# Attention's first pass: row maxima of two heads in one instruction, with the score banks split anew

## The edit

An A item now covers two heads: two matmuls into two neighbouring banks. Off the diagonal one reduce over both banks writes two maxima; on the diagonal the two masked instructions stay, and the pair's banks come free together after the second. A has two such pairs (banks 0 to 3), B has banks 4 and 5. The plan counts an A item with both heads' columns, so that the order of A and B items changes too.

```diff
--- before.py
+++ after.py
@@ -29,7 +29,7 @@
 
 NB = TOP_K * T // P + E - 1
 NU = B * NG
-NA, NBK = 3, 3
+NA, NBK = 2, 2
 
 TERMS = [(0, 0), (0, 1), (1, 0), (1, 1), (0, 2), (2, 0)]
 KR = len(TERMS) * HD
@@ -129,9 +129,9 @@
     for n, (un, c) in enumerate(chunks):
         for i in range(CT):
             n_keys = (c * CT + i + 1) * P
-            for j in range(G):
+            for j in range(0, G, 2):
                 for u in range(c + 1):
-                    a_items.append((min(CH, n_keys - CH * u), ("A", n, un, c, i, j, u)))
+                    a_items.append((2 * min(CH, n_keys - CH * u), ("A", n, un, c, i, j, u)))
         size.append(sum(w for w, x in a_items if x[1] == n))
         last = (c + 1) * CT - 1
         for kt in range(last + 1):
@@ -783,7 +783,7 @@
 
                     if at_b >= PS:
                         act.wait_ge(s_pv, at_b // G - 1)
-                    nc.scalar.activation(probs[:, at_b % PS, d * P:], psum[:, NA + at_b % NBK, 0:CH - d * P], ACT.Exp,
+                    nc.scalar.activation(probs[:, at_b % PS, d * P:], psum[:, 2 * NA + at_b % NBK, 0:CH - d * P], ACT.Exp,
                                          scale=float(HD) ** -0.5).then_inc(s_e, 1)
                     at_b += 1
                 if item[0] == "PV":
@@ -922,12 +922,12 @@
 
                     if at_a >= NA:
                         pe.wait_ge(s_ar, at_a - NA + 1)
-                    bank = at_a % NA
                     k0 = CH * u
                     w = min(CH, (qt + 1) * P - k0)
-                    ins = nc.tensor.matmul(psum[:, bank, 0:w], stack_q[g][0:KR, j, qt * P:(qt + 1) * P],
-                                           stack_k[g][0:KR, j, k0:k0 + w], start=True, stop=True)
-                    ins.then_inc(s_a, 1)
+                    for q in range(2):
+                        ins = nc.tensor.matmul(psum[:, 2 * (at_a % NA) + q, 0:w], stack_q[g][0:KR, j + q, qt * P:(qt + 1) * P],
+                                               stack_k[g][0:KR, j + q, k0:k0 + w], start=True, stop=True)
+                        ins.then_inc(s_a, 1)
                     at_a += 1
                 if item[0] == "B":
                     _, n, un, c, kt, j = item
@@ -941,7 +941,7 @@
 
                     if at_b >= NBK:
                         pe.wait_ge(s_e, at_b - NBK + 1)
-                    bank = NA + at_b % NBK
+                    bank = 2 * NA + at_b % NBK
                     diagonal = kt >= c * CT
                     ins = nc.tensor.matmul(psum[:, bank, 0:CH - d * P], stack_k[g][0:KM, j, kt * P:(kt + 1) * P],
                                            stack_q[g][0:KM, j, c * CH + d * P:(c + 1) * CH], start=True, stop=not diagonal)
@@ -1236,12 +1236,16 @@
                 if item[0] == "A":
                     _, n, un, c, i, j, u = item
                     w = min(CH, (c * CT + i + 1) * P - CH * u)
-                    dve.wait_ge(s_a, at_a + 1)
-                    scores, top_of = psum[:, at_a % NA, 0:w], m_raw[:, n % 2, u, i, j:j + 1]
+                    pair = 2 * (at_a % NA)
                     if u == c:
-                        ins = nc.vector.tensor_tensor_reduce(scores, scores, cbf("mask")[:, CH - w:], 1.0, NEG, ALU.add, ALU.max, top_of)
+                        for q in range(2):
+
+                            dve.wait_ge(s_a, 2 * at_a + q + 1)
+                            scores, top_of = psum[:, pair + q, 0:w], m_raw[:, n % 2, u, i, j + q:j + q + 1]
+                            ins = nc.vector.tensor_tensor_reduce(scores, scores, cbf("mask")[:, CH - w:], 1.0, NEG, ALU.add, ALU.max, top_of)
                     else:
-                        ins = nc.vector.tensor_reduce(top_of, scores, AX.X, ALU.max)
+                        dve.wait_ge(s_a, 2 * at_a + 2)
+                        ins = nc.vector.tensor_reduce(m_raw[:, n % 2, u, i, j:j + 2], psum[:, pair:pair + 2, 0:w], AX.X, ALU.max)
                     ins.then_inc(s_ar, 1)
                     at_a += 1
                 if item[0] == "NP":
```

## The program it belongs to

```python
def _L0_attn_ref(x, ...):
    ...
    scores = jnp.einsum('bhqd,bhkd->bhqk', Q, K) * scale
    causal = jnp.triu(jnp.ones((s, s), dtype=bool), k=1)
    scores = jnp.where(causal[None, None], -jnp.inf, scores)
    attn = jax.nn.softmax(scores, axis=-1)
    out = jnp.einsum('bhqk,bhkd->bhqd', attn, V)
    ...
x = x + _L0_attn_ref(_layernorm(x, axis=-1), ...)
x = x + _L0_ffn_ref(_layernorm(x, axis=-1), ...)
```

## Baseline

| what | before |
| --- | --- |
| time, median of three | 1511.55 us |
| span of the profiled execution | 1524.5 us |
| TensorE (PE) busy | 1408.5 us (92%) |
| VectorE (DVE) busy | 894.5 us (59%) |
| ScalarE (ACT) busy | 508.0 us (33%) |
| line 1244, reduce, 384 times | 251.3 us, 684 ns each |
| line 1242, masked maximum, 256 times | 124.0 us, 497 ns each |
| line 786, exponential, 640 times | 303.1 us, 536 ns each |
| chain that ended last: lines 964, 946, 928 | 9%, 7%, 6% |
| chain that ended last: lines 1244, 1242 | 3%, 2% |
| window 420 to 480 us, busy: TensorE, VectorE, ScalarE | 59.04, 50.76, 41.80 us |

### Profiler output for the unedited kernel

One profiled execution on the slowest core, in us unless ns is written; L12 is line 12 of the kernel. 1 busy time (PEld: TensorE's weight loads), 2 busy tenths in 40 slices (PEclk: granted clock), 3 DMA queues, 4 the chain that ended last, 5 costly groups with the idle time before them and its releaser, 6 DMA issues.

```text
span 1524.5 us, 21932 instructions
## 1 busy us (share of the span) xinstructions
PE 1408.5 (92%) x6059; PEld 702.8 (46%) x6060; DVE 894.5 (59%) x2655; ACT 508.0 (33%) x1042; POOL 451.3 (30%) x431
## 2 busy tenths in 40 slices
PE   6997899999999999899899983799999999999996
PEld 3552223333433333455455542455555555555553
DVE  4898998888788764678687754233333333333331
ACT  4662466666676777112021121011111111111110
POOL 0000000000000000000222242677777777777771
PEclk9997999999999999999999996899999999999998
DMA  7685310310320000566677661244444444444442
GB/s 223 218 240 158 76 39 4 83 38 5 71 55 5 5 5 24 156 185 183 155 177 187 169 98 47 46 70 69 70 69 69 70 69 69 69 70 69 69 69 35
DMA packets 124855, 136.81 MB, mean 90 GB/s; under 512 B 37047, under 2 KB 86591, under 8 KB 124775
## 3 DMA queue, kind: packets, MB, share of 16 engines
q1 hardware_dynamic: 101350, 96.56, 24.5%
q0 software_dynamic: 21520, 37.84, 14.3%
q10 hardware_dynamic: 1904, 1.46, 0.3%
HBM read 87.03 MB, written 48.83 MB: 89 GB/s over the span
## 4 chain that ended last, share of the span: by engine, by line
PE 72%; DVE 13%; DMA 6%; issue 5%; ACT 2%; POOL 1%; SPq 1%; ACTq 0%; DVEq 0%; POOLq 0%
PE psum L1051 27%; PE psum L1062 14%; PE psum L964 9%; PE psum L946 7%; PE psum L928 6%; PE psum L878 3%; DVE arena L1244 3%; DVE psum L1242 2%; PE psum L1034 2%; DMA xq<-xn_rows 2%; DMA xn_rows<-xg 2%; PE psum L949 1%; DVE stats L1125 1%; PE psum L1025 1%; DMA attn_cur<-attn_rows 1%
## 5 line engine op out<-in xcount | busy, mean ns | idle before, releaser
L1051 PE MATMUL psum<-arena,xg_t 128*128 (+2 forms) x1648 | 519.3, 469 | 20.2 <-DVE xg_t L1214 19.9
L1051 PEld LDWEIGHTS psum<-arena,xg_t 128*128 128x128 f32 x1648 | 312.2, 195 | 182.1 <-issue 31.9
L786 ACT ACTIVATE arena<-psum 128x512 f32<-128x512 f32 (+3 forms) x640 | 303.1, 536 | 170.7 <-PE psum L946 84.6
L648 POOL DMA_INDIRECT table<-const,slot_i x64 | 62.3, 973 | 856.4 <-DVE slot_i L1429 750.2
L664 POOL DMA_INDIRECT xq<-xn_rows,quad_rows x284 | 271.4, 956 | 97.1 <-issue 86.5
L1062 PE MATMUL psum<-arena,act_t 128*128 (+3 forms) x618 | 282.5, 593 | 1.2 <-ACT act_t L814 0.7
L1244 DVE TENSOR_REDUCE arena<-psum 128x1 f32<-128x512 f32 x384 | 251.3, 684 | 40.2 <-PE psum L928 39.6
L928 PE MATMUL psum<-arena 96*128 96x512 bf16 (+3 forms) x640 | 217.9, 359 | 18.3 <-DVE arena L1242 9.9
L1325 DVE TENSOR_TENSOR act_sb<-psum,silu 128x352 f32<-128x352 f32 x103 | 54.0, 524 | 279.4 <-ACT silu L836 195.0
L946 PE MATMUL psum<-arena 99*128 99x512 bf16 (+3 forms) x640 | 214.3, 352 | 1.5 <-ACT arena L786 0.4
L836 ACT ACTIVATE silu<-psum 128x352 f32<-128x352 f32 x103 | 47.7, 463 | 462.8 <-PE psum L1051 419.0
(11 more groups left out here) (138 smaller groups left out, 891.7 us busy)
## 6 DMA issues: line engine op xcount, KB each, us to landing
arena<-qk_parts SPq DMA_DIRECT2D x48, 256.0 KB, 6.0
arena<-in_w SPq DMA_DIRECT2D x16, 704.0 KB
arena<-in_x SPq DMA_DIRECT2D x32, 256.0 KB, 4.3
x<-in_x SPq DMA_DIRECT2D x32, 256.0 KB
xn_rows<-xg SPq DMA_DIRECT2D x32, 256.0 KB
xq<-xn_rows SPq DMA_DIRECT2D x128, 64.0 KB
out_rows<-y_sb SPq DMA_DIRECT2D x32, 256.0 KB
qk_parts<-arena SPq DMA_DIRECT2D x16, 384.0 KB, 3.2
```

Of the source, the lines that this page charges most:

```text
L786: nc.scalar.activation(probs[:, at_b % PS, d * P:], psum[:, NA + at_b % NBK, 0:CH - d * P], ACT.Exp, scale=float(HD) ** -0.5).then_inc(s_e, 1)
L1051: i = nc.tensor.matmul(psum[:, bank + k % 2, 0:w], xg_t[:, k % 2, c, :], rhs, start=c == 0, stop=c == DC - 1)
```

## Measured

New time over old: 1.026, so slower.

The kernel after takes 1552.6 us, the median of four runs (1550.46 to 1554.9), against 1511.11 us before (also the median of four). The ratio is 1.026, with a 95% interval of 1.0238 to 1.0282. That is 41.5 us slower, and outside the predicted range.

What follows compares the result with a forecast made beforehand. The prediction took TensorE to set the pace in mid-attention, with VectorE on the chain only locally. 20 us lost in the second pass minus 6 gained on VectorE made 14 us slower: 1,525 us, range 1,504 to 1,545.

Steps and rivals of the forecast that it cites:

- TensorE sets the pace and hardly idles: Mid-attention: a step over 128 keys takes 2.84 us, of which TensorE's matmuls fill 2.75 us.
- With two banks the second pass goes round in 2.63 us: Second-pass score matmuls: cycle 0.22 + 0.99 + 0.39 + 1.03 us; a pair ahead of the value matmuls makes it 3.07.
- The 20 us put in for the second pass: Attention's second pass, third bank given up: half of the 160 steps lose 0.25 us each, 20 us in all.
- 29 us less work on VectorE take about 6 us off the end: First-pass reductions: 192 pairs save 29 us; a fifth of VectorE's work is on the chain, so about 6 us gained.
- The order of items was taken into account only through the second pass: Attention's item order: a pair ahead of the value matmuls adds 0.44 us to the second-pass cycle; no other cost counted.
- The way to the other side that was named, about 1,500 us: Attention: exponentials keep ahead with two banks, VectorE paces dense first-pass stretches, about 12 us come off; chance of faster 0.22.

## Review

### Why the prediction was wrong

The direction was right and the size wasn't: 14 us slower was forecast (20 lost in the second pass, 6 gained on VectorE), 1504 to 1545 us as the range, and 41.5 us (1552.6 us) was measured.

**The main cause.** The second pass lost one of its three PSUM banks, and its score matmuls now wait for exponentials. With that bank split alone (four and two banks, everything else as before) the kernel took 1534.08 us, against 1512.35: 22 us. The exponentials' part of the chain through attention grew from 7 to 43 us in that run and from 7 to 45 us in the changed kernel, and TensorE's weight loads for the second pass's score matmuls waited for exponentials for 113 us before, 203 in that run and 198 in the changed kernel. Halving the exponential's columns in the changed kernel brought it down to 1527.78 us, which is 25 us. The second cause is the new order of items. On top of the split it costs 13 us (1547.48 us, with a pair's banks handed back together and one reduce per bank). Putting the reduce over two banks in makes it 1552.6 us; of these last 5 us only 2 lie in attention. The shares hang on the sequence: the new order alone, with the old banks, cost 21 us (1533.34), and on top of it the split costs 14 (banks handed back in pairs).

**TensorE sets the pace and hardly idles: right.** This is why a wait put into its step came through to the end.

**With two banks the second pass goes round in 2.63 us, so a step stays near 2.84 us unless a whole pair of first-pass matmuls stands ahead of the value matmuls: this step failed.** The wait that it names is real: a step's second score matmul waits for the last exponential of the step before. But the round is longer than reckoned. Taken from the starts in the timelines, 26 of the 84 steps at full width have the two passes strictly alternating; their median is 2.80 us before and 3.10 us with two banks for the second pass, whether the first has three or four. With four and two banks the round takes 1.00 us from the value group to the score matmul behind it (0.99 was reckoned), 0.42 until its exponential starts (0.39), 1.09 for two exponentials (1.03), 0.05 until the held score matmul starts (nothing) and 0.54 from there to the next value group (0.22). The last term is the one that was mis-sized: a first-pass matmul stands there even where no pair does.

A second wait was not reckoned with at all and ends within 0.05 us of the first in these steps. A step's first score matmul needs the bank that was filled two score matmuls earlier, right behind the value matmuls. During those 0.99 us ScalarE works off the two banks it has and then waits (0.94 us in one such step), so this round trip starts afresh after each value group. It takes 1.08 us, where four matmuls in a row take 0.88.

Both waits run through all of attention. In the changed kernel the first score matmul of a step starts within 0.1 us of the end of the exponential that frees its bank in 121 of 160 steps, and the second in 106; before, with three banks, it was 1 and 37. Of the two commonest orders of its full steps, one has a pair right ahead of the value matmuls (12 steps, median 3.21 us, where 3.07 was reckoned) and one has none there (20 steps, 3.05, where 2.84 was). The 20 us put in for the second pass came close to the 22 of the split alone, but by luck: the alternating steps, for which no loss was forecast, lost too.

The Trainium skill (TensorE: Matmul & The Clock Gate, "Single matmul latency" and "Back-to-back issue gap") tells the two prices of a matmul apart: by its formulas an estimate for 512 columns is (398 + 512) / 2.4 = 379 ns for one by itself at 2.4 GHz, and 512 / 2.4 + 2.5 = 216 ns for the isolated gap between two; for a sustained stream of weight loads and matmuls it states about 131 ns. The granted clock here was 1.00 from 160 to 610 us, which is 2.4 GHz. The trace agrees with the first two, with an exponential starting 0.42 us after its score matmul (hand-over included) and 0.22 us between matmuls in a row; it doesn't agree with 131 ns.

**29 us less work on VectorE take about 6 us off the end: this didn't come.** The work did shrink: 1222 ns for two banks against 2 x 685. But with two reduces of one bank in its place, the changed kernel was no slower, 1547.48 against 1552.6 us. Of these 5 us, 2 lie in attention; the rest lies behind it, where both kernels are the same, so whether the wide reduce costs anything in this order stays open. One instruction over two banks starts in this kernel only when both are filled, and gives both back only at its end; TensorE and VectorE then hand over in pieces of 1.2 us. Where the two matmuls of a pair were set apart by one of the second pass, nearly as in the old order, this cost much: 1566.85 us, with VectorE waiting 118 us for TensorE and TensorE 69 us for VectorE in the first pass. With the old order, the same split and one reduce per bank, each bank handed back by itself, these were 87 and 20 us, and the time 1534.08 us. The Trainium skill (Perfetto Trace Analysis, "Optimizing Scalar/DVE Operations") gives both sides: larger operations can help if the engine is saturated, and "If Scalar/Vector aren't saturated, but are causing bubbles on other engines, breaking up instructions may allow work to be completed sooner." The two runs with the pair's matmuls set apart agree with the second, by 33 us; VectorE was busy for 50.76 of 60 us in mid-attention before.

**The order of items was taken into account only through the second pass: this step failed too, a term put at nothing.** With the old banks (three and three) and one reduce per bank, the new order alone took 1533.34 us, 21 us more than before. TensorE's waits for VectorE went from 53 to 86 us there, probably because two first-pass matmuls in a row want two of three banks. In the changed kernel, with four banks, that wait is 28 us, and the 21 and the 22 us don't add up to its loss. How the order costs 13 us on top of the bank split is less clear, as that run also hands a pair's banks back together. Full steps with six or more first-pass matmuls went from 16 of 3.53 us on average (old order, four and two banks) to 25 of 3.69 us (new order, one reduce per bank), while the others stayed at 3.13 and 3.12 us. So dense first-pass stretches bear most of what the full steps lost; that was read from traces, and no run isolates it.

**The way to the other side that was named, about 1,500 us, didn't come up:** the exponentials didn't keep ahead with two banks.

### What to carry to other kernels

Before taking a buffer from a loop between two engines, follow one buffer all the way round (filled, handed over, read, handed back, filled again), and set against it the work that the filling engine has in between; start where the other engine has just run dry, here behind 0.99 us of value matmuls. Here it came to 1.08 against 0.88 us. Follow every buffer so: the loop through the second bank, with the value matmuls in it, came to 3.10 us where 2.63 was reckoned, mainly because one matmul in it was left out.

An instruction that spans two buffers also takes and releases two at once. Here the 150 ns saved per pair brought no time, and with the pair's matmuls set apart the coarser hand-over went with a loss of 33 us.

### What was not expected of the hardware

The reduce over two PSUM banks ran at the pace of one long row: 1222 ns for 1024 columns, where one bank of 512 took 685 ns, so 537 ns for the second bank.

The order of items cost about as much as the bank split: 21 us with everything else as before, though each engine did the same instructions, in another order.
